# Expert attention as one written-out pipeline of 128 head pairs, with a doubled input buffer

**Trace summary.** One profiled execution on the slowest core, in us unless ns is written; L12 is line 12 of the kernel. 1 busy time (PEld: TensorE's weight loads), 2 busy tenths in 40 slices (PEclk: granted clock), 3 DMA queues, 4 the chain that ended last, 5 costly groups with the idle time before them and its releaser, 6 DMA issues. The chain is left out here.

```text
span 3075.3 us, 62301 instructions
## 1 busy us (share of the span) xinstructions
PE 2824.6 (92%) x23360; PEld 1983.1 (64%) x23360; DVE 2477.2 (81%) x4154; ACT 1567.7 (51%) x3741; POOL 1233.3 (40%) x1411
## 2 busy tenths in 40 slices
PE   6999999997899999999999999997699999999997
PEld 4777777775455555555555555554588888888886
DVE  6888888886788888888888888885688887888875
ACT  6777777775444444444444444443234343343432
POOL 2444444342355555555555555555022222222222
PEclk9999999998999999999999999998899999999998
DMA  3111111110010000000101000001988788787881
GB/s 107 34 53 46 50 38 48 52 43 26 25 34 31 23 31 30 33 27 34 34 31 34 30 24 30 30 30 56 256 188 201 172 202 192 183 198 173 200 188 45
DMA packets 94916, 250.68 MB, mean 82 GB/s; under 512 B 10240, under 2 KB 55936, under 8 KB 78208
## 3 DMA queue, kind: packets, MB, share of 16 engines
q1 hardware_dynamic: 94592, 246.39, 31.7%
HBM read 210.70 MB, written 35.65 MB: 80 GB/s over the span
## 5 line engine op out<-in xcount | busy, mean ns | idle before, releaser
L138 PE MATMUL b_shared<-expert_weights,b_srcT 128*128 128x512 f16 (+1 forms) x4032 | 922.8, 376 | 17.7 <-DVE b_mixed L1013 16.3
L138 PE MATMUL c_acc<-output_weights,expert_weights 128*128 128x256 f16 x4096 | 681.9, 274 | 0.0
L138 PEld LDWEIGHTS b_shared<-expert_weights,b_srcT 128*128 128x128 f16 x4032 | 382.9, 98 | 417.9 <-issue 30.3
L138 PE MATMUL c_acc<-c_output_low,expert_weights 128*128 128x256 f16 x2048 | 560.9, 274 | 22.1 <-DVE expert_weights L1583 22.1
L1679 ACT CAST expert_weights<-c_gated 128x1024 f16<-128x1024 f32 x256 | 259.1, 1012 | 538.3 <-DVE c_gated L1576 322.0
L860 POOL TENSOR_TENSOR b_partial<-b_mixed 128x512 f32<-128x512 f32 x256 | 363.6, 1420 | 213.0 <-DVE b_mixed L1013 194.8
L138 PEld LDWEIGHTS c_acc<-output_weights,expert_weights 128*128 128x128 f16 x4096 | 402.6, 98 | 49.9 <-issue 0.3
L336 POOL TENSOR_SCALAR a_probs<-a_probs,a_inv_sum 128x256 f32<-128x256 f32 x512 | 259.5, 527 | 436.3 <-DVE a_inv_sum L388 436.3
L1150 ACT ACTIVATE b_probs<-b_pair,b_neg_max 128x256 f32<-128x256 f32 x512 | 239.6, 477 | 371.1 <-DVE b_neg_max L1021 371.1
L1583 DVE TENSOR_TENSOR expert_weights<-c_gated,expert_weights 128x1024 f16<-128x1024 f32 x256 | 312.0, 1219 | 101.0 <-ACT expert_weights L1679 96.8
L1576 DVE TENSOR_TENSOR c_gated<-expert_weights,c_headsT 128x1024 f32<-128x1024 f32 x256 | 323.7, 1265 | 59.2 <-DMA expert_weights<-gateT_scratch 43.9
(11 more groups left out here) (135 smaller groups left out, 4676.5 us busy)
## 6 DMA issues: line engine op xcount, KB each, us to landing
expert_weights<-gateT_scratch SPq DMA_DIRECT2D x256, 512.0 KB, 11.9
headsT_scratch<-b_headsT SPq DMA_DIRECT2D x64, 256.0 KB, 2.4
c_headsT<-headsT_scratch SPq DMA_DIRECT2D x32, 512.0 KB, 12.1
a_raw_next<-in_b_weights SPq DMA_DIRECT2D x16, 656.0 KB, 4.0
b_raw_next<-in_c_wo SPq DMA_DIRECT2D x16, 512.0 KB, 3.7
a_x_in<-in_x SPq DMA_DIRECT2D x16, 256.0 KB, 4.3
a_ctx_raw<-in_ctxT SPq DMA_DIRECT2D x16, 256.0 KB, 4.5
a_mask<-in_mask SPq DMA_DIRECT2D x16, 256.0 KB, 2.7
```

What stands on the lines that cost most here:

```text
L138: mm = nc.tensor.matmul(out, lhs(a), rhs(b), start=(first and n == 0), stop=(last and n == len(PASSES) - 1))
```

**Starting point.**

| | us |
|---|---|
| time, median of 3 runs | 3076.86 |
| the profiled execution's own time | 3077.07 |
| its span in the profile | 3075.3 |
| TensorE busy (matrix products) | 2824.6 (92%) |
| VectorE busy | 2477.2 (81%) |
| ScalarE busy | 1567.7 (51%) |
| GpSimd busy | 1233.3 (40%) |
| first and last gate weighing (`b_mixed`), start | 788.2 and 2131.3 |
| granted TensorE clock, mean share of full speed | 0.984 |

**Reference program.**

```python
# x: (16, 256, 256) after the cross attention and a layer norm; 16 heads of 64, 8 experts, top 2
q = _rope(jnp.einsum('bsd,hdp->bhsp', x, Wq))
k = _rope(jnp.einsum('bsd,hdp->bhsp', x, Wk))
gv = _gate(x, Wsel_v)                       # sigmoid, all but the two largest of 8 set to 0
v = jnp.einsum('bsd,bhse,hedp->bhsp', x, gv, Wv)
att = jax.nn.softmax(jnp.einsum('bhsp,bhtp->bhst', q, k) / np.sqrt(P), axis=-1)
o = jnp.einsum('bhst,bhtp->bhsp', att, v)
go = _gate(x, Wsel_o)
return jnp.einsum('bhsp,bhse,hepd->bsd', o, go, Wo)   # this last line is the third stage's
```

**Modification.** It replaces the loop by one written-out list of 128 steps per engine, numbers the work in PSUM banks by that list, keeps the input `src` in two buffers with two semaphores each for load and store, and normalises the input two batches ahead. In a step TensorE turns the probabilities first and makes the next scores second; on VectorE the remainder of the turned probabilities stands ahead of the row maximum, and on ScalarE the turned probabilities' copy ahead of the exponentials. One projection of queries or keys stands in each step. Of the first batch's gates, those of the values are made before the first pair and those of the output in its first three steps. Some waits (`settle`) are left out.

```diff
-        src = sb("src", [P, ST, D])
+        src = sb("src", [P, 2, ST, D])
...
-        QK_STEPS = {2: 0, 3: 1, 6: 2, 7: 3}
...
-            body += {1: ["xT+"], 2: ["sel+"], 7: ["gT0", "gT1"]}.get(s, [])
-            body += [f"p{QK_STEPS[s]}.{st}+" for st in range(ST)] if s in QK_STEPS else []
...
+        def extra_jobs(g):
+
+            i, s = g // PAIRS, g % PAIRS
+            names = []
+            if s == 0:
+                names.append(("p", i, 3, 1))
+            if i + 1 < B:
+                if s == 0:
+                    names.append(("xT", i + 1, 0, 0))
+                else:
+                    names.append(("p", i + 1, (s - 1) // 2, (s - 1) % 2))
+                if s == 2:
+                    names.append(("sel", i + 1, 0, 0))
+            if s == 7:
+                names += [("gT", i, st, 0) for st in range(ST)]
+            return names
...
         @block.vector
...
-            make_gates(None, 0, range(GATE_STEPS))
             dve.wait_ge(rope_loaded, 32)
-            for unit in range(3):
-                rotate(None, unit, unit if unit else None, range(4))
-            job_low(None, "qkT0+", qk_parts(0))
-            row_max(None, 0)
-            job_low(None, "qkT1+", qk_parts(1))
+            rotate(0, 0, range(4))
+            rotate(0, 1, range(4))
+            job_low(qk_parts(0), "qkT", 0, 0, 0)
+            row_max(0)
+            job_low(qk_parts(1), "qkT", 1, 0, 0)
+            make_gates(0, (0,), range(GATE_STEPS))
             for k in range(2):
                 for st in range(ST):
-                    mix(None, 0, k, st, 0)
+                    mix(0, k, st)
+            moments_of(1)
+            normalise(1)
+            rotate(0, 2, range(4))
...
-                    if more:
-                        row_max(i, s)
-                        mix(i, s, 0, 0, ahead, last)
-                    between(s, 0)
-                    turned_low(i, s)
-                    if more:
-                        mix(i, s, 0, 1, ahead, last)
-                    if s < PAIRS - 2 or not last:
-                        job_low(i, turn_job(s), qk_parts(s), last)
...
+            for g in range(STEPS):
+                ahead = g + 1 < STEPS
+                turned_low(g)
+                if ahead:
+                    row_max(g + 1)
+                    mix(g + 1, 0, 0)
+                between(g, 0)
+                if ahead:
+                    mix(g + 1, 0, 1)
+                if g + 2 < STEPS:
+                    job_low(qk_parts(g + 2), "qkT", g + 2, 0, 0)
...
         @block.scalar
...
-                    if more:
-                        exponent(i, s, 0, par if s < PAIRS - 1 else nxt)
-                    turned_high_part(i, s)
-                    if more:
-                        exponent(i, s, 1, par if s < PAIRS - 1 else nxt)
-                    values_high(i, s)
...
+                turned_high_part(g)
+                if g + 1 < STEPS:
+                    exponent(g + 1, 0)
+                values_high(g)
+                if g + 1 < STEPS:
+                    exponent(g + 1, 1)
...
         @block.tensor
...
-                    if more:
-                        scores(i, s)
-                        values(i, s, 0, 0, ahead, last)
-                    turn_probs(i, s)
-                    if more:
-                        values(i, s, 0, 1, ahead, last)
-                    if s < PAIRS - 2 or not last:
-                        turn_qk(i, turn_job(s), last)
-                    if more:
-                        values(i, s, 1, 0, ahead, last)
-                        values(i, s, 1, 1, ahead, last)
...
-                    if s < PAIRS - 2 or not last:
-                        jobs.wait_read(pe, i, turn_job(s), last)
-                    weigh_values(i, s)
-
-            every_pair_of_batches(pe, batch)
+            for g in range(STEPS):
+                turn_probs(g)
+                if g + 1 < STEPS:
+                    scores(g + 1)
+                    values(g + 1, 0, 0)
+                    values(g + 1, 0, 1)
+                if g + 2 < STEPS:
+                    turn_qk(g + 2)
+                if g + 1 < STEPS:
+                    values(g + 1, 1, 0)
+                    values(g + 1, 1, 1)
+                for name in extra_jobs(g):
+                    extra(*name)
+                weigh_values(g)
```

More of the change, by code:

```diff
@@ L775, in phase_expert_attention @@
[L775 to L778, removed]
+        src_stored = [sem("src_stored0"), sem("src_stored1")]
+        headsT_stored, gateT_stored = sem("headsT_stored"), sem("gateT_stored")
+        QK_UNITS = [(0, 0), (1, 0), (0, 1), (1, 1)]
+        def extra_jobs(g):
[13 more added lines that the diff above has]
+            return names
@@ new lines, in phase_expert_attention @@
+        order = [("xT", 0, 0, 0)] + [("p", 0, unit, st) for unit in range(2) for st in range(ST)]
+        order += [("sel", 0, 0, 0), ("qkT", 0, 0, 0), ("qkT", 1, 0, 0)]
+        order += [("p", 0, 2, 0), ("p", 0, 2, 1), ("p", 0, 3, 0)] + [("v", 0, k, st) for k in range(2) for st in range(ST)]
+        for g in range(STEPS):
+            values_of = [("v", g + 1, k, st) for k in range(2) for st in range(ST)] if g + 1 < STEPS else []
+            turned = [("qkT", g + 2, 0, 0)] if g + 2 < STEPS else []
+            order += values_of[0:2] + turned + values_of[2:4] + extra_jobs(g)
@@ new lines, in phase_expert_attention, with wait_free, wait_done @@
+        number = {name: n for n, name in enumerate(order)}
+        split_number = {name: n for n, name in enumerate(x for x in order if x[0] in ("xT", "qkT"))}
+        jobs_done = [sem(f"jobs_done{n}") for n in range(4)]
+        jobs_free = [sem(f"jobs_free{n}") for n in range(4)]
+        def wait_free(eng, *name):
+            eng.wait_ge(jobs_free[number[name] % 4], number[name] // 4 + 1)
+            return number[name] % 4
+        def wait_done(eng, *name):
+            eng.wait_ge(jobs_done[number[name] % 4], number[name] // 4 + 1)
+            return number[name] % 4
@@ L811, in _ @@
             store_src(0)
-            def batch(i, par, last):
+            store_src(1)
+            for i in range(B):
+                store_heads_at = {2: 0, 4: 2, 6: 4}
                 for s in range(PAIRS):
-                    if s == 0 and not last:
-                        sp.wait_ge(src_stored, 16 * i + 32)
+                    if s == 0 and i + 2 < B:
+                        sp.wait_ge(src_stored[i % 2], 16 * (i // 2) + 16)
                         settle(sp, t)
-                        sp.wait_ge(score_done, PAIRS * i + 1)
+                        wait_done(sp, "xT", i, 0, 0)
                         settle(sp, t)
[L820 to L824, removed]
+                        load_x(i + 2)
+                    if s in store_heads_at:
+                        store_heads(PAIRS * i + store_heads_at[s])
                     if s == 3:
@@ L836, in _ @@
[L836 to L840, removed]
+                store_heads(PAIRS * i + PAIRS - 2)
+            for n in range(2):
+                sp.wait_ge(src_stored[n], 16 * B // 2)
+            sp.wait_ge(gateT_stored, 16 * B)
+            sp.wait_ge(low_stored, 16 * B)
+            sp.wait_ge(headsT_stored, 16 * (PAIRS // 2) * B)
@@ L852, in rstd_of, with sum_halves @@
                 nc.gpsimd.tensor_tensor(rstd[:], rstd[:], t.minus_half[:, 0:ST], ALU.pow).then_inc(rstd_done, 1)
[L854 to L859, removed]
+            def sum_halves(g, k):
+                wait_read(pool, "v", g, k, 1)
+                if g > 0:
+                    pool.wait_ge(v_ready, g)
@@ L878, in _ @@
             rstd_of(0)
+            rstd_of(1)
             for k in range(2):
[L880 to L892, removed]
@@ L894, in _ @@
-            every_pair_of_batches(pool, batch)
+                sum_halves(0, k)
+            for g in range(STEPS):
+                i, s = g // PAIRS, g % PAIRS
+                sum_experts(g)
+                values_low(g)
+                if g + 1 < STEPS:
+                    sum_halves(g + 1, 0)
+                if s == 0 and i + 2 < B:
+                    rstd_of(i + 2)
+                if g + 1 < STEPS:
+                    sum_halves(g + 1, 1)
         @block.vector
@@ L898, in _, with chain @@
             GATE_STEPS = 17
[L899 to L903, removed]
+            links = itertools.count(1)
+            def chain(instruction):
+                instruction.then_inc(dve_chain, 1)
+                return next(links)
             def moments_of(i):
-                dve.wait_ge(x_loaded, 16 * i + 16)
+                dve.wait_ge(x_loaded[i % 2], 16 * (i // 2) + 16)
                 for st in range(ST):
-                    last_ = nc.vector.bn_stats(stats[:, st, :], src[:, st, :])
-                step(last_)
-                settle(dve, t)
+                    last_ = nc.vector.bn_stats(stats[:, st, :], src[:, i % 2, st, :])
+                dve.wait_ge(dve_chain, chain(last_))
                 for st in range(ST):
@@ L926, in make_gates @@
```

(189 more changed lines are left out.)

391 lines of the change are left out of this document (138 added, 253 removed).

**Effect.** The edit saved 1.1% of the run time.

The changed kernel took 3043.44 us (median of 4 runs, 3041.05 to 3045.18) against 3076.57 us before: a ratio of 0.9892, 95% interval 0.9875 to 0.9909, or 33 us less. The forecast was 2990 us, 2945 to 3040: the direction was right, the gain much smaller than forecast, and the time lies above the range.

The account below looks back on a forecast made before the run. The prediction took TensorE (367 of 400 us busy) and VectorE (340) to bound the expert attention. Its terms, 83 + 12 - 20 + 10 = 85 us off 3076.57 us, gave 2990 us, range 2945 to 3040.

Parts of the forecast that it names:

- The product and the hand-over behind it lose 0.65 us a step, 83 us in all: Expert attention on TensorE: transposes between value product and next scores hide ScalarE's heads copy, saving 83 us over 128 steps.
- The loop's turn costs 12 us: Expert attention's loop: writing out the list removes 7 turns, 6.8 us in four turns, saving 12 us.
- 20 us are given back, since VectorE waits for the queries' and keys' copy: VectorE in the pair steps: queries' and keys' subtraction waits behind a row maximum and four exponentials; 20 us taken back.
- The front gets 10 us shorter: Before the first pair: only half of the gates and two of three rotations are needed, about 10 us less.
- The sum: Whole kernel: 83 + 12 - 20 + 10 = 85 us saved.
- The way to the other side, VectorE's cycle at 10.9 us: VectorE's pair steps: later exponentials delay the low part, 0.2 us more in 128 steps, 3105 us; chance of slower 0.05.

**Why the prediction was too optimistic.**

A batch has eight steps of one pair of heads each, counted from 0 to 7, and a step is measured on TensorE from one product of probabilities and values to the next.

The main cause of the outcome: the new order takes a wait of 0.47 us for ScalarE's copy of the heads out of TensorE's step and so shortens its own list by 0.39 us in each of 128 steps, 50 us, and the written-out list saves the loop's turns, 10 us; but VectorE cannot follow where it has most to do, so about 19 us come back as longer waits of TensorE for VectorE, and 4 us are lost in the front. In the spans 36 us remain, and 33 us in the times. With the order put back on all three engines the kernel is only 12 us slower than the changed one: TensorE's bare step grows by 0.51 us, and its waits fall from 4.2 to 1.1 us a batch. With the choice of experts left out for all batches but the first, the kernel took 2993.9 us, 53 us less. These differences and those below are taken from the ratios to the kernel before, which took 3078.9 or 3078.6 us beside these runs and 3076.6 us beside the changed kernel.

Point by point:

- **"The product and the hand-over behind it lose 0.65 us a step, 83 us in all": right in its mechanism, too large in its size.** This is the step that failed most. Before the change the scores started 1.32 us after the value product that they follow; I took 0.65 us as the product's own time, which no row gives (its row has 0.85 us, the tail included). After the change whatever follows the product starts 0.78 us behind it, although nothing is waited for, so 0.54 us were to be had and not 0.67. And the transposes were not free to move: they hold TensorE for 1.03 us in the new place, 0.88 us in the old, where their weight loads had no idle time of 0.20 us before them. The gain is 0.54 less 0.15, or 0.39 us, and a step without extras went from 8.67 to 8.28 us: 50 us in 128 steps, not 83.
- **"The loop's turn costs 12 us": nearly right.** The last step of a loop turn was longer by 1.0 to 3.2 us in six batches, 9.7 us together.
- **"20 us are given back, since VectorE waits for the queries' and keys' copy": right in size, half right in cause.** TensorE's waits beyond its bare list rose from 2.9 to 4.2 us a batch, 19 us in 15 batches. About half of this rise stands in step 1 (from 0.4 to 1.0 us), the rest behind VectorE's choice of the experts (from 2.5 to 3.2 us). The 1 us of step 1 comes from the low part of the next input, which now stands behind the remainder of the probabilities and the row maximum; with the old order on VectorE and ScalarE alone the kernel took 3029.3 us, 17 us less. The 3.2 us stand in steps 6 and 7. With these operations left out the two steps were as long as TensorE's list (9.58 and 9.80 us). With ScalarE's copy of queries and keys moved ahead of two exponentials it took 3018.0 us, 29 us less. With GpSimd's sums cut to a sixty-fourth from the fourth pair on it took 3004.1 us, 42 us less, and the gate operations that had taken 1.64 us took 0.69. I had counted VectorE's operations and its wait for ScalarE, but not that its operations with two inputs in SBUF wait for GpSimd's additions. They did so before the change too (1.64 us for the same operation). The savings of these runs overlap and do not add up.
- **"The front gets 10 us shorter": wrong in its sign.** The first product of probabilities and values came 45.97 us after the stage's first statistics before the change, and 49.82 us after them now. The halved gates were real, but the second batch's normalisation and a rotation were put ahead of VectorE's first step, and TensorE waited 7.65 us for a bank. This is read from the trace; that moving the two back would mend it was not tried. That the gates now stand behind the projections is not the reason: with them put back ahead, the first product came later still, at 808.5 instead of 804.7 us, in one run.
- **The sum** with the measured terms is 50 + 10 - 19 - 4 = 37 us against a change of the span of 36.0 us. The forecast was 85. How the spread projections, the halved gates and the doubled input share in the waits was not tried one by one.
- **"The way to the other side, VectorE's cycle at 10.9 us", did not come**: five of eight steps of a batch are as long as TensorE's list (9.58, 10.89, 10.01 us). Nor did TensorE alone set the pace, as the 12 us for the whole order put back show.

The Trainium skill, "SBUF — State Buffer", section "Who interferes with whom", says that a VectorE instruction with two inputs in SBUF contends with a GpSimd instruction that reads SBUF, and its section "SBUF: two separate sides" that the later of the two is held until the other has ended. The traces agree: the product of two SBUF tiles that met an addition on GpSimd took 1.64 us and ended 0.56 us after it, and 0.69 us where the additions were cut; the row maximum, which reads PSUM, took 1.21 us in both.

**What to carry to other kernels.**

Split the price of a hand-over into idle time and the time that the engine needs anyway, and price the piece that is moved in between by its start-to-start time in the new place. When the leading engine gets faster, look for the stretch where the follower has most work (here the choice of experts, steps 3 to 6 of VectorE's list in each batch), since the gain comes back there as waits for buffers, while the average busy share (85%) looks harmless. And list the follower's instructions that share a path with a third engine: a wait that the profile books as busy time is found by comparing like operations, not in the list of waits.

**What the runs showed of the hardware.**

- VectorE's tensor-by-tensor operations of 128x512 with both inputs in SBUF took 0.69 us alone and 1.64 us when GpSimd added at the same time; the profile counts the difference as busy. GpSimd's own addition took 1.27 us alone, and 1.64 us in that meeting.
- TensorE's weight loads stand idle for about 0.2 us ("issue") where the tile of the array changes its shape, with nothing to wait for: 0.20 us from the product of probabilities and values (128x64) to the transposes (128x128), 0.17 us from there to the scores (64x128), 0.21 us from these to the value products (128x128), and 0.21 to 0.42 us from a 128x128 group to the product of values and probabilities. Between float16 value products and the float32 transposes of queries and keys, of the same shape, no such gap is listed, before or after the change, nor before the transposes of probabilities where they follow value products; so the change of type alone does not account for the gaps. After the change the gaps before the transposes and the scores are 15.5 and 12.8 us in 800.

The rows for the second point, from the timeline and the waits after (the waits from 1000 to 1800 us):

```profile
1415.65 0.58 PEld L1322 LDWEIGHTS b_pair<-b_probsT,b_v 128*64 128x64 f16 x12 [0.42 <-issue]
1416.43 0.86 PEld L1310 LDWEIGHTS b_pair<-ident,b_probs 128*128 128x128 f32 x8 [0.20 <-issue]
1417.45 0.55 PEld L1297 LDWEIGHTS b_pair<-b_qkT 64*128 64x128 f16 x12 [0.17 <-issue]
1418.21 2.27 PEld L130 LDWEIGHTS b_shared<-expert_weights,b_srcT 128*128 128x128 f16 x12 [0.21 <-issue]
```

```profile
PEld b_pair L1310 <- issue: 15.5, 78, 0.2
PEld b_pair L1297 <- issue: 12.8, 77, 0.2
```

And the timeline before, where the transposes follow value products of their own shape:

```profile
1408.62 0.98 PEld L138 LDWEIGHTS b_shared<-expert_weights,b_srcT 128*128 128x128 f16 x6 [0.21 <-issue]
1409.72 1.01 PEld L1294 LDWEIGHTS b_pair<-ident,b_probs 128*128 128x128 f32 x8
```
